# Two graph layers on one core: rows scaled half a unit ahead, sums of 128 columns, three index buffers

## The edit

`weigh` runs half a unit ahead of the sums and tile stores come after it; the three scaled pieces of a chunk's one-hot move from VectorE to ScalarE (`pieces`); the unit's window becomes 128 nodes wide and its one-hots are built in two parts; the third radial layer comes before the sums instead of after them, so `step_b` is split; the index lists get three buffers and are loaded a unit earlier; the bias product uses 128 rows (all but one of them zeros); the places of the chunks in a unit come from a table. Small buffers move to a tile of their own, `edge_sb`.

```diff
-WU = 64
+WU = 128
+SPOTS = {0: (0, 0, 0, 0), 2: (0, 1, 0, 1), 3: (1, 1, 0, 1)}
...
 # SyncE
+                def load_idx(u, k9, i):
+                    for j in range(2):
+                        sp.wait_ge(got1[(i + 1) % 2][j], k9 * (16 * G))
+                    sp.dma_start(idx_1[:, i % 3, :].rearrange("p (j g) -> p j g", g=G), unit_of(src_u, u)).then_inc(idx_in[i % 3], 16)
...
+                            load_idx(start + (k * U + (i + 1)), k * UP + i // 2, i + 1)
+                            load(start + (k * U + i), pz * R1 + k * UP + i // 2, i)
...
 # ScalarE
+                def pieces(k, c):
+                    act.wait_ge(chunk_lo, pz * NH + k * GC + c + 1)
+                    for w in range(3):
+                        last = nc.scalar.activation(hot_lo[:, c % 2, w, :], hot_lo[:, c % 2, 3, :], ACT.Copy,
+                                                    scale=cols[:, 2 + w, c % GC:c % GC + 1])
+                    last.then_inc(chunk_hot, 1)
...
+                    pieces(0, 0)
+                    weigh(0, 0, 0)
                     with act.Fori(0, NPER) as k:
                         for i in range(U):
-                            if i - 1 in TILED:
-                                n = TILED.index(i - 1) + 1
-                                store_tile(k * len(TILED) + n, pz * NTR + k * len(TILED) + n)
+                            spot = SPOTS[BUILDS[i]]
+                            c = B_SUM[i] + 1
                             for j in range(2):
-                                weigh(use, k9, i, j)
+                                m = V_SUM[i] + j
                                 if j < STEPS[i]:
                                     steps(k, m)
+                                for _ in range(spot[2 * j]):
+                                    if c < GC:
+                                        pieces(k, c)
+                                    c += 1
+                                if j < STEPS[i]:
                                     rest(k, m)
+                                for _ in range(spot[2 * j + 1]):
+                                    if c < GC:
+                                        pieces(k, c)
+                                    c += 1
+                                weigh(k * UP + (i + j) // 2, i + j, 1 - j)
+                                if j == 0 and i - 1 in TILED:
+                                    n = TILED.index(i - 1) + 1
+                                    store_tile(k * len(TILED) + n, pz * NTR + k * len(TILED) + n)
...
 # TensorE
                 def step_b(k, m):
                     turn = pz * NU + k * VU + (m + 2)
+                    pe.wait_ge(r1_ready, turn + 1)
+                    third(m % 2, turn - 2)
+
+                def step_c(k, m):
+                    turn = pz * NU + k * VU + (m + 2)
                     pe.wait_ge(r2_ready, turn)
                     turn_attr((m + 3) % 2, turn + 1, pz * (NU // 2) + k * (VU // 2) + (m + 3) // 2)
-                    pe.wait_ge(r1_ready, turn + 1)
-                    third(m % 2, turn - 2)
...
-                    nc.tensor.matmul(tile_ps[0:TR, :], ones[0:1, 0:TR], bias_sb[:, :], start=True, stop=False)
+                    nc.tensor.matmul(tile_ps[0:TR, :], ones[:, 0:TR], bias_sb[:, :], start=True, stop=False)
...
                             for j in range(2):
-                                for _ in range(spot[j]):
-                                    chunk(k, c)
-                                    c += 1
                                 m = V_SUM[i] + j
                                 if j < STEPS[i]:
                                     step_a(k, m)
+                                for _ in range(spot[2 * j]):
+                                    chunk(k, c)
+                                    c += 1
+                                if j < STEPS[i]:
+                                    step_b(k, m)
                                 sums(use, i, j)
                                 if j < STEPS[i]:
-                                    step_b(k, m)
+                                    step_c(k, m)
...
-                            for _ in range(spot[2]):
-                                chunk(k, c)
-                                c += 1
+                                for _ in range(spot[2 * j + 1]):
+                                    chunk(k, c)
+                                    c += 1
...
 # VectorE
+                    some = slice(part * G, part * G + G)
+                    last = nc.vector.tensor_tensor(hot_u[:, s, some, :], bc(ps[:, IOTA, 0:WU], 1, G), bc(rel_1[:, some], 2, WU), ALU.is_equal)
+                    if part == 1:
+                        last.then_inc(hot1[s], 1)
...
-                    for n in range(3):
-                        nc.vector.tensor_scalar(hot_lo[:, c % 2, n, :], ps[:, IOTA, 0:P], lo, w[:, n, :], ALU.is_equal, ALU.mult)
-                    nc.vector.tensor_scalar(hot_col[:, c % 2, 0:CW], ps[:, IOTA, 0:CW], col, None, ALU.is_equal).then_inc(chunk_hot, 1)
+                    nc.vector.tensor_scalar(hot_lo[:, c % 2, 3, :], ps[:, IOTA, 0:P], lo, None, ALU.is_equal)
+                    nc.vector.tensor_scalar(hot_col[:, c % 2, 0:CW], ps[:, IOTA, 0:CW], col, None, ALU.is_equal).then_inc(chunk_lo, 1)
```

More of the change, by code:

```diff
@@ L71 @@
 assert NTR * TR == N and NPER * len(TILED) + LEFT + 1 == NTR and OFF % 2 == 0
+assert U % 6 == 0 and (2 * R1) % 6 == 4
 MT = 8
@@ L143, in build @@
         wn_sb = sb("wn_sb", [P, 2, D])
-        bias_sb = sb("bias_sb", [1, D])
+        bias_sb = sb("bias_sb", [P, D])
+        edge_sb = sb("edge_sb", [P, 1664])
         m1_sb = sb("m1_sb", [P, 4, P])
@@ L207, in build @@
         zeros = acc[:, 0, 0:(NPAD - N) * D // P]
-        wts = [(ws_sb[:, :, :], w_self.rearrange("(k p) n -> p k n", p=P)), (bias_sb[:, :], bias.unsqueeze(0))]
+        wts = [(ws_sb[:, :, :], w_self.rearrange("(k p) n -> p k n", p=P)), (bias_sb[0:1, :], bias.unsqueeze(0))]
         for g in range(8):
@@ L342, in _ @@
                 dve.sem_inc(s_zx, 1)
-                for to, value in ((m1_sb[:], 0.0), (m2_sb[:], 0.0), (m3_sb[:], 0.0), (cst, 0.0), (neg, -1)):
+                for to, value in ((m1_sb[:], 0.0), (m2_sb[:], 0.0), (m3_sb[:], 0.0), (bias_sb[:, :], 0.0), (cst, 0.0), (neg, -1)):
                     nc.vector.memset(to, value).then_inc(s_v0, 1)
-                count[0] += 5
+                count[0] += 6
                 step(nc.vector.memset(eps_sb[:, :], EPS))
@@ L484, in build @@
         x1o = mlp[:, 1792:2048]
[L485 to L499, removed]
+        hot_u = tail[:, 0:2048].rearrange("p (s k w) -> p s k w", s=2, k=8)
+        edge_i = tail[0:3 * GC, 2048:2176].bitcast(I32)
+        edge_w = tail[0:3 * GC, 2048:2176]
+        edge_d = tail[0:2 * GC, 2176:2304].bitcast(I32)
+        edge_f = tail[0:3 * GC, 2304:2432]
+        rel_d = tail[0:2 * GC, 2432:2560]
+        hot_lo = edge_sb[:, 0:512].bitcast(BF16).rearrange("p (b w n) -> p b w n", b=2, w=4)
+        hot_col = edge_sb[:, 512:856].bitcast(BF16).rearrange("p (b n) -> p b n", b=2)
+        first_d = edge_sb[0:2 * GC, 856:857]
+        rel_1 = edge_sb[:, 864:872]
+        idx_1 = edge_sb[:, 872:896].bitcast(I32).rearrange("p (s k) -> p s k", s=3)
+        dsti_1 = edge_sb[:, 896:912].bitcast(I32).rearrange("p (s k) -> p s k", s=2)
+        wgt = edge_sb[:, 912:928].rearrange("p (s k) -> p s k", s=2)
+        cols = edge_sb[:, 928:1088].rearrange("p (a c) -> p a c", a=5)
+        w_bf = edge_sb[:, 1088:1120].bitcast(BF16).rearrange("p (a c) -> p a c", a=2)
         ZA, ZB, S2B, AB, MISC, IOTA = 0, 1, 2, 3, 4, 5
@@ L514, in edge_sem @@
             return done_sems[-1]
-        idx_in = [edge_sem(f"idx_in{s}") for s in range(2)]
+        idx_in = [edge_sem(f"idx_in{n}") for n in range(3)]
         dst_in = [edge_sem(f"dst_in{s}") for s in range(2)]
+        got1 = [[edge_sem(f"got1_{s}{j}") for j in range(2)] for s in range(2)]
+        chunk_lo = edge_sem("chunk_lo")
         wgt_in = [edge_sem(f"wgt_in{s}") for s in range(2)]
-        got1 = [[edge_sem(f"got1_{s}{j}") for j in range(2)] for s in range(2)]
         weighed = [[edge_sem(f"weighed{s}{j}") for j in range(2)] for s in range(2)]
@@ L549, in edges_of @@
             return tab[ds(g * GE, GE)].rearrange("(c e) -> c e", e=P)
-        def spots(n):
-            return [(n + 2) // 3, (n + 1) // 3, n // 3]
+        IDX_USES = [(2 * R1 - n + 2) // 3 for n in range(3)]
         with nc.Block() as block:
@@ L557, in _, with load @@
             def _(sp):
-                def load(u, use, k9, i):
+                def load_idx(u, k9, i):
+                    for j in range(2):
+                        sp.wait_ge(got1[(i + 1) % 2][j], k9 * (16 * G))
+                    sp.dma_start(idx_1[:, i % 3, :].rearrange("p (j g) -> p j g", g=G), unit_of(src_u, u)).then_inc(idx_in[i % 3], 16)
+                def load(u, use, i):
                     s = i % 2
-                    for j in range(2):
-                        sp.wait_ge(got1[s][j], k9 * (16 * G))
```

(140 more changed lines are left out.)

## The computation

```python
# layer 0
h = jnp.maximum(_layernorm(x, axis=-1), 0.0)
gathered = support[edge_src] * edge_weight[:, None]      # support = h @ W_neighbor
act_neighbor = jax.ops.segment_sum(gathered, edge_dst, num_segments=N_NODES)
x = x + (h @ W_self + act_neighbor + bias)
# layer 1, radial network on 16 numbers per edge; r goes into the messages
r = jax.nn.silu(edge_rbf @ M1)
r = jax.nn.silu(r @ M2)
r = jax.nn.silu(r @ M3)
```

## The kernel as it stood

| what | value |
|---|---|
| median of 3 runs | 4581.5 us (4572.32 to 4595.72) |
| the profiled execution | 4565.49 us |
| its span | 4563.7 us |
| TensorE busy (PE) | 3974.6 us, 87% |
| VectorE (DVE) / ScalarE (ACT) busy | 2734.9 us, 60% / 2307.2 us, 51% |
| GpSimd (POOL) busy | 2867.2 us, 63% |
| granted TensorE clock, mean | 0.928 of full speed |

### Profiler output for the unedited kernel

One profiled execution on the slowest core, in us unless ns is written; L12 is line 12 of the kernel. 1 busy time (PEld: TensorE's weight loads), 2 busy tenths in 40 slices (PEclk: granted clock), 3 DMA queues, 4 the chain that ended last, 5 costly groups with the idle time before them and its releaser, 6 DMA issues. The chain is left out here.

```text
span 4563.7 us, 88266 instructions
## 1 busy us (share of the span) xinstructions
PE 3974.6 (87%) x23398; PEld 2971.0 (65%) x23398; DVE 2734.9 (60%) x6935; ACT 2307.2 (51%) x7123; POOL 2867.2 (63%) x3000
## 2 busy tenths in 40 slices
PE   4888888888888888888889999999999999999984
PEld 2676767676767675767666666666666666666654
DVE  5424343434343425243368888888888888888866
ACT  4444444444444444444465555555555555555532
POOL 5555656565656555656157777777777777777722
PEclk9888989898888888888799999999999999999997
DMA  6444444444444444444555445444444444444433
GB/s 196 132 110 127 124 130 125 127 124 129 119 130 114 127 115 130 113 126 120 178 172 134 132 132 135 132 132 134 132 132 134 132 132 135 132 133 134 132 87 114
DMA packets 633403, 596.45 MB, mean 131 GB/s; under 512 B 414102, under 2 KB 485927, under 8 KB 632376
## 3 DMA queue, kind: packets, MB, share of 16 engines
q0 software_dynamic: 142384, 386.86, 30.3%
q1 hardware_dynamic: 453156, 146.30, 13.1%
q10 hardware_dynamic: 37576, 59.98, 3.7%
HBM read 500.61 MB, written 92.25 MB: 130 GB/s over the span
## 5 line engine op out<-in xcount | busy, mean ns | idle before, releaser
L1167 POOL DMA_INDIRECT work<-up_tab,work x1616 | 1539.1, 952 | 496.3 <-issue 447.8
L622 POOL DMA_INDIRECT acc<-h_tab,work x1328 | 1255.0, 945 | 923.1 <-DMA work<-in_src 431.6
L1450 ACT ACTIVATE work<-work 128x64 f32<-128x64 f32 x4848 | 1201.3, 334 | 835.3 <-DMA work<-up_tab,work 835.3
L798 PEld LDWEIGHTS ps<-work,acc 128*128 128x128 f32 x5312 | 670.6, 203 | 390.8 <-ACT acc L652 360.7
L1478 PE MATMUL ps<-mlp,work 128*128 128x128 f32 x3232 | 764.3, 318 | 150.6 <-DVE work L1523 140.9
L798 PE MATMUL ps<-work,acc 128*128 128x64 f32 x5312 | 696.5, 288 | 212.4 <-ACT acc L652 212.3
L1465 PE MATMUL ps<-m_diag,work 128*128 128x512 f32 x1616 | 802.7, 620 | 9.6 <-DMA work<-r_tab 9.6
L652 ACT ACTIVATE acc<-acc,work 128x256 f32<-128x256 f32 x1328 | 561.3, 495 | 486.5 <-DVE mlp L1022 357.4
L1478 PEld LDWEIGHTS ps<-mlp,work 128*128 128x128 f32 x3232 | 492.1, 192 | 479.5 <-issue 290.7
L1481 PE MATMUL ps<-mlp,work 128*128 128x32 f32 x3232 | 629.5, 277 | 0.0
L1480 PE MATMUL ps<-mlp,work 128*128 128x32 f32 x3232 | 498.0, 236 | 0.0
(11 more groups left out here) (240 smaller groups left out, 4445.3 us busy)
## 6 DMA issues: line engine op xcount, KB each, us to landing
r_tab<-acc ACTq DMA_DIRECT2D x202, 256.0 KB, 2.5
work<-r_tab SPq DMA_DIRECT2D x202, 256.0 KB
work<-up_tab,work POOLq DMA_INDIRECT x1616
acc<-h_tab,work POOLq DMA_INDIRECT x1328
mlp<-in_edge_attr SPq DMA_DIRECT2D x198, 64.0 KB
h_tab<-work SPq DMA_DIRECT2D x10, 640.0 KB, 6.7
work<-x_tab SPq DMA_DIRECT2D x1, 6400.0 KB, 21.3
x_tab<-mlp ACTq DMA_DIRECT2D x50, 125.0 KB
```

The source lines that it names most:

```text
L622: pool.indirect_dma_start(out=rows_1[:, s, q, :], out_offset=None, in_=h_tab, in_offset=bass.IndirectOffsetOnAxis(ap=idx_1[:, s, q:q + 1], ...
L798: mm = nc.tensor.matmul(sums_ps[s][:, half * WU:(half + 1) * WU], rows_1[:, s, q, half * P:(half + 1) * P], hot_u[:, s, q, :], start=(q == ...
L1167: pool.indirect_dma_start(out=rows_g[:, s, q, :], out_offset=None, in_=table, in_offset=bass.IndirectOffsetOnAxis(ap=idx[:, s, q:q + 1], a ...
L1450: last = nc.scalar.activation(x1s[:, j, v, g, :], rows_g[:, s, q, (v + 1) * C:(v + 2) * C], ACT.Copy, scale=sh[:, s, a:a + 1])
```

## Measured

Run time went up by 0.7%.

The changed kernel takes 4616.7 us (median of 8 runs, 4600.64 to 4626.73) beside 4582.5 us for the kernel before (8 runs, 4563.04 to 4605.65). The ratio is 1.007, 95% interval 1.0041 to 1.0099: slower by 0.7%. The forecast had been 4430 us.

A forecast was written before the change was run, and what follows sets the result against it. The prediction took TensorE, busy 87% of the first graph layer, to set the pace. From 4581 us it took 60 us of idle time and 90 us of clock, giving 4431; it predicted 4430 us, range 4290 to 4580 us.

The forecast's parts named there:

- which its idle time can hold: ScalarE, first graph layer: three pieces per chunk, roughly 1 us for each of 288 chunks, were claimed to fit its idle time.
- The wait before the sums: TensorE's 173 us stand until ScalarE has scaled the rows; scaling half a unit ahead was to leave 30 us.
- The 35 us wait for the third activation: TensorE's 35 us wait in the first graph layer, claimed to go entirely.
- The wait before the third layer: TensorE waits for the first activation to leave its PSUM bank: some 0.8 us, 146 times where no chunk stands between, 117 us.
- 143 + 35 - 117: TensorE's idle balance: sums' wait and third activation's wait saved, third radial layer's new wait added; about 60 us gained.
- The clock: First graph layer, granted 0.87 to 0.90: fewer long holes and more columns win back half of some 10%, 90 us.
- almost free: Sums of 128 columns on TensorE: claimed to cost nearly nothing over 64 columns (129 ns each), pace set by weight loads.
- the sum of 4431: Forecast time in us: 4581 less 60 for the idle balance and 90 for the clock.
- The other side: New 0.8 us waits with ScalarE's longer queue cost 200 us or more, hold clock down: about 4620 us; slower, chance 0.12.

## Review

### Why the prediction was wrong

**The main cause.** The change lost more than it gained through one order in one queue. It moved the three pieces of each chunk's one-hot to ScalarE and put the last of them in front of the scaling of the next rows. The pieces wait for a one-hot that VectorE makes only after the attribute copy (its copy of the transposed edge attributes out of PSUM, the input of the first radial layer). That copy waits for a transpose that TensorE does only after the sums, and the next sums wait for what stands behind the pieces on ScalarE: the scaling, or the first activation, which releases the third layer in front of the sums. The work closes to a ring of 7.23 us per half unit, in which ScalarE stands 2.31 us idle. With nothing changed but that ScalarE scales before those pieces, the kernel took 4266.4 us instead of 4616.7, 0.931 of the kernel before; with the pieces back on VectorE, 4262.2 us. So the order costs 350 us, and the change without it is worth about 7%. The Trainium skill, TensorE: Matmul & The Clock Gate, section "Architectural detail: the array is 16× 32×32, not 1× 128×128", says that "ACT/DVE are strict FIFO" (ScalarE and VectorE take their work strictly in order); the trace agrees: the scaling, whose rows were there, started at 1075.75 us, as the pieces ahead of it ended, and before them ScalarE had stood 2.31 us.

**The step that failed: "which its idle time can hold".** The prediction set the pieces (about 1 us for each of 288 chunks) against ScalarE's idle time and counted nothing for them; where they stood, they cost 350 us. As a sum the step holds: the kernel with the scaling first, at 4266.4 us, has the same pieces on the same engine. What failed was to ask only for room and not for the place: what the pieces wait for, and what stands behind them. All of that could be read from the changed kernel, in the order of calls on ScalarE and on VectorE.

**The wait before the sums: expected to shrink to 30 us.** It was 173.3 us before the change and 166.9 us after, in the stretch from 228 to 2050 us. Scaling half a unit ahead does work: with the scaling put ahead of the pieces, it was 38.7 us there. It was the ring that used the lead up. The 35 us wait for the third activation went, as forecast.

**The wait before the third layer: expected at 117 us**, as 146 waits of 0.8 us for an activation that no chunk covers. It measured 243.0 us over the run. The estimate was right for what it described: with the scaling ahead of the pieces there were 145 waits of about 0.75 us, and 54 of 0.31 us where a chunk stands between, 127.6 us in all. The other half of the 243.0 us was again ScalarE coming late: 54 waits of 1.82 us and 54 of 1.38 us.

**Waits were added up as if independent.** The balance of TensorE's idle time, "143 + 35 - 117" (sums, third activation, third layer), treats each as removable by itself. With the third layer put back behind the sums, its 243.0 us vanished, but the kernel gained only 76 us, because the sums' wait rose from 199.3 to 312.2 us and a wait of 45.3 us for the third activation came up. In a ring, most of a wait that is taken out appears at the next joint.

**The clock: expected 90 us.** That more columns win back clock was right, the size low. With the window set back to 64 nodes the granted clock in the first graph layer fell from 0.96 to 0.88 and the time rose by 130 us, with nearly the same waits. So the wider window alone gave back 130 us, where 90 had been counted for all causes together, and it hid more than a third of the ring's 350 us in the result. The width itself was rightly called almost free: at full clock a burst of 16 sums takes 1.95 us with 128 columns and 1.89 us with 64.

**Two errors of opposite sign.** Without the ring the forecast would have been too high: the kernel with the scaling first, 4266.4 us, lies 165 us under the sum of 4431 and below the range. Against the kernel before, its TensorE stands 78 us less (511.5 against 589.1 us; 60 had been counted) and is busy 226 us less (3748.1 against 3974.6 us; 90 had been counted), while the mean granted clock rose from 0.928 to 0.982. So the idle balance was about right, and the clock term was mis-sized by more than half. The 186 us by which the sum was too low are the ring's 350 us less these 165.

**The other side, as it was named, 4620 us.** This way to a slower kernel was new waits in front of the third layer, with ScalarE's longer queue, costing 200 us or more and holding the clock down. The time came out there, and ScalarE's queue before the first activation was part of it, but the agreement of the number is luck: the clock rose instead (0.87 to 0.96), the load was harmless, and the order in the queue, which it did not name, was the cause.

**What stays open.** Which of the remaining parts of the change (three index buffers, 128 rows in the bias product, tile stores moved) gives how much of the 7% was not tried. Nor was the third layer put back behind the sums in the kernel with the scaling first, where its new place still goes with 127.6 us of waits: whether that place gains or costs there is not shown. A kernel with each unit's chunks ahead of the third layer instead, at 4422.8 us, was not taken apart into its new waits for pieces (76.8 us) and for the attribute copy (37.5 us).

### What to carry to other kernels

When work moves to an engine with idle time, write down for the moved instruction what it waits for and what stands behind it in that engine's order. If its producer hangs, over any number of engines, on the consumer of what stands behind it, a ring is closed, and idle time in the sum does not help. Put first in the queue what is ready and urgent, and last what depends on the newest work; here that exchange of two calls was worth 350 us at equal load. And do not add up waits of several engines: follow one turn of the loop by its start times, and compare that period with TensorE's own work.

### What was not expected of the hardware

- Sums of 128 columns in place of 64 brought a higher granted clock at little cost in pace. The two kernels differ in the width of the sums and in what VectorE does with them; with 64 columns the granted clock in the first layer was 0.88, with 128 columns 0.96, with TensorE idle in the same places. At 64 columns a burst of sums after a 3.30 us stand took 3.42 us, where others took 1.89 us; at 128 columns, in the changed kernel, the burst after a 3.08 us stand took 2.05 us (shown above at 1084.73 us). The width does not settle it alone: with the third layer behind the sums, also at 128 columns, a burst after a 3.29 us stand took 3.65 us, and that kernel had 0.94 in the first layer. First the kernel with 64 columns, then that with the third layer behind the sums:

```profile
1011.05 1.89 PE L838 MATMUL ps<-work,acc 128*128 128x64 f32 x16
...
1016.80 3.42 PE L838 MATMUL ps<-work,acc 128*128 128x64 f32 x16 [3.30 <-ACT acc L667]
```

```profile
1029.99 3.65 PE L838 MATMUL ps<-work,acc 128*128 128x128 f32 x16 [3.29 <-ACT acc L667]
```

- The clock is part of the price of a wait. The kernel before has half units of 6.00 us where its clock is full (first radial layer at 1026.15 and at 1032.15 us; granted clock 1.00 from 1026 to 1040 us), the kernel with the scaling first has 6.17 us (third layer at 1086.92 and 1093.09 us), and yet the latter is faster by 312 us. In the kernel before, the sums stand 2.35 us for the scaling in the halves without a radial step (0.46 us in the other, at 1097.22 us), and the stretch behind one such stand, from 1040 to 1049 us, ran at a granted clock of 0.62. Over the first layer it had 0.87 to 0.90, the kernel with the scaling first 0.98 to 1.00.

```profile
1040.35 2.32 PE L798 MATMUL ps<-work,acc 128*128 128x64 f32 x16 [2.35 <-ACT acc L652]
```
